# Cross-attention ahead of a mixture of experts: masking straight from PSUM, denominators from sums made on GpSimd, and a new order of the engines' work

**Profiler page.** One profiled execution on the slowest core, in us unless ns is written; L12 is line 12 of the kernel. 1 busy time (PEld: TensorE's weight loads), 2 busy tenths in 40 slices (PEclk: granted clock), 3 DMA queues, 4 the chain that ended last, 5 costly groups with the idle time before them and its releaser, 6 DMA issues. The chain is left out here.

```text
span 1875.6 us, 38477 instructions
## 1 busy us (share of the span) xinstructions
PE 1630.2 (87%) x11844; PEld 1350.0 (72%) x11845; DVE 1137.8 (61%) x1798; ACT 685.2 (37%) x1084; POOL 712.5 (38%) x892
## 2 busy tenths in 40 slices
PE   5888998989999974679948999999999999979992
PEld 4666776767777753669837888888888888868881
DVE  4777777777677763999713444444444444437775
ACT  4556666665666653111102222222222222221210
POOL 1444433443344333089212222222222222217776
PEclk9999999999999987789969999999999999999996
DMA  4465555455555555412235455655555556539987
GB/s 176 163 214 198 207 204 195 171 186 201 182 173 209 178 187 192 170 46 79 69 106 179 176 174 179 213 202 179 178 175 174 179 180 221 190 110 326 313 260 221
DMA packets 104906, 343.84 MB, mean 183 GB/s; under 512 B 12928, under 2 KB 14976, under 8 KB 99456
## 3 DMA queue, kind: packets, MB, share of 16 engines
q1 hardware_dynamic: 77600, 211.87, 31.9%
q0 software_dynamic: 27232, 131.09, 21.0%
HBM read 610.30 MB, written 132.12 MB: 396 GB/s over the span
## 5 line engine op out<-in xcount | busy, mean ns | idle before, releaser
L63 PE MATMUL up_ps<-expert_weights,rows_t 128*128 x1728 | 435.2, 401 | 10.6 <-issue 10.6
L63 PEld LDWEIGHTS up_ps<-expert_weights,rows_t 128*128 128x128 f32 x1728 | 316.6, 190 | 72.0 <-issue 11.0
L746 DVE TENSOR_TENSOR probs<-probs,bound 128x1024 f32<-128x1024 f32 x128 | 186.4, 1497 | 93.6 <-ACT probs L560 93.6
L1390 POOL DMA_INDIRECT rows<-xn_rows,token_of_place x144 | 145.9, 1013 | 222.9 <-PE rows_ps L1426 195.5
L1542 DVE TENSOR_TENSOR hidden<-up_ps,silu_g 128x256 f32<-128x256 f32 x144 | 61.2, 425 | 275.8 <-ACT silu_g L1512 275.8
L63 PE MATMUL down_ps<-expert_weights,hidden_t 128*128 x864 | 219.9, 390 | 1.0 <-DVE hidden_t L1546 1.0
L63 PEld LDWEIGHTS down_ps<-expert_weights,hidden_t 128*128 128x128 f32 x864 | 162.1, 188 | 34.8 <-issue 1.3
L1627 POOL DMA_INDIRECT picked_rows<-sorted_y,place_of x128 | 147.4, 1151 | 71.7 <-issue 38.7
L1512 ACT ACTIVATE silu_g<-up_ps 128x256 f32<-128x256 f32 x144 | 55.4, 385 | 324.4 <-PE up_ps L63 324.4
L301 POOL TENSOR_TENSOR expert_part_low<-expert_part,expert_part_high 128x1536 fp32r<-128x1536 f32 x36 | 142.2, 3949 | 71.4 <-ACT expert_part_high L599 71.4
L1502 ACT CAST rows_t<-rows_ps 128x512 fp32r<-128x512 f32 x144 | 84.5, 587 | 227.6 <-PE rows_ps L1426 227.6
(11 more groups left out here) (193 smaller groups left out, 2688.3 us busy)
## 6 DMA issues: line engine op xcount, KB each, us to landing
expert_weights<-weights_high POOLq DMA_DIRECT2D x144, 1536.0 KB
expert_weights<-weights_low POOLq DMA_DIRECT2D x144, 1536.0 KB
sorted_y<-result SPq DMA_DIRECT2D x144, 256.0 KB, 2.0
expert_part<-in_w_experts SPq DMA_DIRECT2D x36, 768.0 KB, 6.5
weights_high<-expert_part_high SPq DMA_DIRECT2D x36, 768.0 KB, 3.3
weights_low<-expert_part_low SPq DMA_DIRECT2D x36, 768.0 KB, 4.0
ctx_in<-in_ctx_t SPq DMA_DIRECT2D x16, 512.0 KB, 4.0
x_in<-in_x SPq DMA_DIRECT2D x16, 512.0 KB, 6.2
```

The lines of the kernel that those rows point to most:

```text
L63: instruction = nc.tensor.matmul(out, left, right, start=(first and n == 0 and k == 0), stop=(last and n == len(pairs) - 1 and k == 2))
L746: nc.vector.tensor_tensor(x, x, bound[:, st:st + 1, :].to_broadcast([P, 4, S]), ALU.min).then_inc(masked, 1)
L1390: pool.indirect_dma_start(rows[:, b % 4, :], None, xn2_rows, bass.IndirectOffsetOnAxis(ap=plan["token"][:, b:b + 1], axis=0), bounds_check ...
```

**Old kernel.**

| what | value |
|---|---|
| median of 3 runs | 1871.2 us (1869.38 to 1873.55) |
| profiled execution | 1877.24 us, span 1875.6 us |
| busy in the span | PE 1630.2 us (87%), DVE 1137.8 (61%), POOL 712.5 (38%), ACT 685.2 (37%) |
| from 400 to 700 us, inside attention | PE 265.59 us, DVE 217.99, ACT 189.75, POOL 120.30; granted clock 0.98 |
| from 700 to 780 us, end of attention and start of routing | PE 38.50 us, DVE 49.55; granted clock 0.68 |
| VectorE's mask minimum (L746) | 128 operations, 186.4 us, 1497 ns each |
| ScalarE's ReLU (L560) | 128 operations, 135.7 us, 1114 ns each |
| GpSimd's low half of an expert part (L301), 128 x 1536 | 36 operations, 142.2 us, 3949 ns each |

**Task.**

```
x: 16 x 256 x 512, ctx: 16 x 256 x 512, mask: 16 x 256 x 256, all matrices fp32, 16 heads of 32
def sparse_norm(scores, nbias):
    t = relu(scores + nbias[0]); t = t * t
    return t / (t.sum(-1, keepdims=True) + 1e-32)
def xattn(iQ, iK, mask):
    rq = iQ @ Wq.T;  rk, rv = split(iK @ Wkv.T)          # 16 heads
    scores = einsum('bqhd,bshd->bhqs', rq, rk) / sqrt(32)
    scores = where(mask, -1e32, scores)
    o = einsum('bhqs,bshd->bqhd', sparse_norm(scores, nbias), rv)
    return o @ Wo.T
x = x + xattn(layernorm(x), ctx, mask)
x = x + ffn(layernorm(x))       # 16 experts, top 4 of each token, and a shared expert
```

**Modification.**

- ReLU and mask become one operation of VectorE, which reads the scores from PSUM and takes the maximum with -nbias and the minimum with a bound that is now -nbias where the mask is set; ScalarE's square adds nbias. The scale moves into the queries' halves. The scores' banks are free once VectorE has masked.
- GpSimd adds the two key tiles of the squared scores, and TensorE multiplies only that sum by ones, in a step of its own (`denominators`), which stands later in its order than the product with the values. The division waits for both.
- The layer norm's normalisation and the bound move from VectorE to ScalarE, and GpSimd computes the shift -mean * rstd for it in two more small operations.
- The orders of ScalarE, VectorE and GpSimd change; expert parts are loaded into two buffers instead of one.
- The semaphores of the attention stage are kept and cleared in the routing stage.

The allocations, the loops over a last batch beyond the heads, the waits on constants and some preparation are left out here.

```diff
@@ -180,6 +191,14 @@
                 return 3 * i
             return 2 * i + 2 + (min(i - (B - 2), 2) if isinstance(i, int) and i >= B - 2 else 0)
 
+        def turn_of(i, n):
+
+            return ((nth_half(i) if isinstance(i, int) else 0) + n) % 2
+
+        def loads_of(i, n):
+
+            return (nth_half(i) + n) // 2 + 1 if isinstance(i, int) else i + 2
+
         def pick(ap, i, *more):
             if isinstance(i, int):
...
-            load_part(0, 0, 0)
+            load_part(0, 0, 0, 0)
+            load_part(0, 1, 1, 1)
 
             def body(i, back=True, ahead2=True, more=True):
+                count = len(halves(i))
                 split = [(*half, nth_half(i) + n) for n, half in enumerate(halves(i))]
+                after = halves(i + 1)[0:2] if not isinstance(i, int) or i + 1 < HEADS else []
+                ahead = [(*half, (nth_half(i) if isinstance(i, int) else 0) + n, nth_half(i) + n)
+                         for n, half in enumerate(halves(i) + after)][2:]
+                ahead = [(e, h, turn % 2, nth) for e, h, turn, nth in ahead] + [None] * (2 - len(after))
                 if ahead2:
                     load(x_in[:], pick(tokens, i + 2), xn_ready, ST * (i + 2), x_loaded)
                     load(ctx_in[:], pick(T["ctx_t"], i + 2), ctx_low, i + 2, ctx_loaded)
                 store_part(*split[0])
-                load_part(*split[1])
+                if ahead[0]:
+                    load_part(*ahead[0])
                 if back:
                     back_stores(i - 1, i)
                 else:
-                    at_least(sp, bound_ready, ST)
+                    at_least(sp, bound_ready, 1)
                 if more:
 
                     sp.dma_start(mask[:], pick(T["mask_t"], i + 1)).then_inc(mask_loaded, 16)
-                store_part(*split[1])
-                for half in split[2:]:
-                    load_part(*half)
-                    store_part(*half)
...
             pool.wait_ge(zeroed, 1)
             nc.gpsimd.affine_select(out=ident[:], in_=ident[:], compare_op=ALU.not_equal, fill=1.0, base=0,
                                     pattern=[[-1, P]], channel_multiplier=1).then_inc(ident_ready, 1)
-            pool.wait_ge(consts_made, 3)
-
-            def inverse_std(which, n, var, eps_ready, done):
+            pool.wait_ge(consts_made, 5)
+
+            def inverse_std(which, n, var, eps_ready, done, shift_done):
 
                 at_least(pool, var, ST * (n + 1))
                 nc.gpsimd.tensor_tensor(var_eps[:, which, :], mean_var[:, which, :, 1], eps[:],
                                         ALU.add).then_inc(eps_ready, 1)
-                at_least(pool, eps_ready, n + 1)
+                nc.gpsimd.tensor_tensor(minus_mean[:, which, :], zeros[:], mean_var[:, which, :, 0],
+                                        ALU.subtract).then_inc(eps_ready, 1)
+                at_least(pool, eps_ready, 2 * (n + 1))
...
+                                        ALU.mult).then_inc(shift_done, 1)
 
             def context_low(n):
                 at_least(pool, ctx_high, n + 1)
                 nc.gpsimd.tensor_tensor(ctx_t[:, 1, :, :], ctx_in[:], ctx_t[:, 0, :, :].bitcast(F32),
                                         ALU.subtract).then_inc(ctx_low, 1)
 
-            def expert_low(nth):
+            def expert_low(nth, turn):
                 at_least(pool, part_high_ready, nth + 1)
                 at_least(pool, part_stored, 32 * nth)
-                nc.gpsimd.tensor_tensor(part_low[:], part[:], part_high[:].bitcast(F32),
+                nc.gpsimd.tensor_tensor(part_low[:], part[:, turn, :], part_high[:].bitcast(F32),
                                         ALU.subtract).then_inc(part_low_ready, 1)
...
+                nc.gpsimd.tensor_tensor(pair_sum[:, c % 2, :, :], probs[:, c % 2, 0, :, :], probs[:, c % 2, 1, :, :],
+                                        ALU.add).then_inc(pairs_ready, 1)
+
             def body(i, back=True, next1=True, next2=True):
                 if next1:
                     context_low(i + 1)
-                expert_low(nth_half(i))
+                add_tiles(i, 0)
                 if back:
-                    inverse_std(1, i - 1, var2, eps2, rstd2)
+                    inverse_std(1, i - 1, var2, eps2, rstd2, shift2)
+                add_tiles(i, 1)
                 output_low(i, 0)
+                if next2:
+                    inverse_std(0, i + 2, var1, eps1, rstd1, shift1)
+                expert_low(nth_half(i), turn_of(i, 0))
+                add_tiles(i, 2)
                 output_low(i, 1)
-                if next2:
-                    inverse_std(0, i + 2, var1, eps1, rstd1)
-                expert_low(nth_half(i) + 1)
+                add_tiles(i, 3)
                 output_low(i, 2)
                 output_low(i, 3)
+                expert_low(nth_half(i) + 1, turn_of(i, 1))
                 for n in range(2, len(halves(i))):
-                    expert_low(nth_half(i) + n)
+                    expert_low(nth_half(i) + n, turn_of(i, n))
 
             context_low(0)
-            inverse_std(0, 0, var1, eps1, rstd1)
-            inverse_std(0, 1, var1, eps1, rstd1)
...
@@ -390,7 +425,7 @@
             def scores(i, c):
                 at_least(pe, q_ready, 2 * i + c // 2 + 1)
                 at_least(pe, k_ready, 2 * i + c // 2 + 1)
-                at_least(pe, positive, 8 * i + 2 * c)
+                at_least(pe, masked, 8 * i + 2 * c)
                 for st in range(ST):
                     tile = slice(st * P, (st + 1) * P)
                     for k, (left, right) in enumerate(((0, 0), (0, 1), (1, 0))):
@@ -406,15 +441,20 @@
                 at_least(pe, probs_ready, 8 * i + 2 * c + 2)
                 at_least(pe, v_ready, ST * (i + 1))
                 at_least(pe, o_ready, 4 * i + c)
-                for what in range(2):
-                    for st in range(ST):
-                        for j in range(4):
-                            h = 4 * c + j
-                            left = ones[:] if what else v_nat[:, st, h * HEAD_DIM:(h + 1) * HEAD_DIM]
-                            last = nc.tensor.matmul(av[32 * j:32 * j + 32, what, :], left, probs[:, c % 2, st, j, :],
-                                                    start=(st == 0), stop=(st == ST - 1), tile_position=(0, 32 * j),
-                                                    skip_group_check=True)
+                for st in range(ST):
+                    for j in range(4):
+                        h = 4 * c + j
+                        last = nc.tensor.matmul(av[32 * j:32 * j + 32, 0, :], v_nat[:, st, h * HEAD_DIM:(h + 1) * HEAD_DIM],
+                                                probs[:, c % 2, st, j, :], start=(st == 0), stop=(st == ST - 1),
+                                                tile_position=(0, 32 * j), skip_group_check=True)
                 last.then_inc(av_ready, 1)
+
+            def denominators(i, c):
+                at_least(pe, pairs_ready, 4 * i + c + 1)
+                for j in range(4):
+                    last = nc.tensor.matmul(av[32 * j:32 * j + 32, 1, :], ones[:], pair_sum[:, c % 2, j, :], start=True, stop=True,
+                                            tile_position=(0, 32 * j), skip_group_check=True)
+                last.then_inc(sum_ready, 1)
 
             def o_unit(j, t):
                 at_least(pe, o_low, 4 * (j + 1))
@@ -480,6 +520,7 @@
                 attend(i, 0)
                 if more:
                     q_unit(n, 0)
+                denominators(i, 0)
                 scores(i, 2)
                 if back:
                     xn2t_unit(j, 0, more)
@@ -487,6 +528,7 @@
                 attend(i, 1)
                 if back:
                     gate_unit(j, more)
+                denominators(i, 1)
                 scores(i, 3)
                 if more:
                     q_unit(n, 1)
@@ -495,9 +537,12 @@
                 attend(i, 2)
                 if more:
                     k_unit(n, 1)
+                denominators(i, 2)
                 attend(i, 3)
                 if more:
                     v_unit(n, 0)
+                denominators(i, 3)
+                if more:
...
                 at_least(act, v_done, ST * n)
                 copy(ctx_t[:, 0, :, :], ctx_in[:]).then_inc(ctx_high, 1)
 
+            def normalise(dst, src, which, n, shift_done, done):
+                at_least(act, shift_done, n + 1)
+                for t in range(ST):
+                    nc.scalar.activation(dst[:, t, :], src[:, t, :], ACT.Identity, bias=shift[:, which, t:t + 1],
+                                         scale=rstd[:, which, t:t + 1]).then_inc(done, 1)
+
+            def normalise1(n):
+                at_least(act, xn_turned, ST * n)
+                normalise(xn, x_in, 0, n, shift1, xn_ready)
+
+            def normalise2(j):
+                at_least(act, xn2_kept, 16 * j)
+                normalise(xn2, x1, 1, j, shift2, xn2_ready)
+
+            def make_bound(i):
+
```

(131 more changed lines are left out.)

49 lines of the change are left out of this document (26 added, 23 removed).

**Forecast.** TensorE was taken to set the pace: 36.0 us without waits plus 6.9 us of waits gives 42.9 us a pass, 1.15 us over 41.74. Over 14 passes that is +16 us on 1871: 1887 us, range 1860 to 1912.

**Outcome.** Change in run time: +3.5%.

The changed kernel takes 1938.5 us (median of 4 runs, 1937.25 to 1941.04) where the kernel before takes 1870.29 us beside it: a ratio of 1.0349, with a 95% interval of 1.033 to 1.0367. It is 68 us slower. The profiled execution has a span of 1937.4 us, against 1875.6 us before. That is 61.8 us more; the profiled execution of the kernel before took 1877.24 us, some 6 us over its median.

A forecast was written before the change was run, and what follows sets the result against it.

The forecast's parts named there:

- the new waits: TensorE in a steady pass: waits of 2.7, 1.3, 2.5 and 0.4 us created by the new order, together 6.9 us.
- the first wait: TensorE ahead of the second product with the values: 1.3 us for the division, the keys' low half also coming late.
- the second: TensorE ahead of the fourth scores: some 2.5 us until VectorE's third masking, behind a division, queries and moments, frees the banks.
- The two old gaps: TensorE's waits of 0.55 us for VectorE's low halves and 1.49 us for ScalarE's copies: should close, another 2.0 us saved.
- The work without waits: TensorE in a steady pass: near 36 us, with half of the 4.0 us of products with ones saved.
- The other side: Attention: masking straight from PSUM without ReLU lets VectorE run early, scores never wait; 40.4 us a pass, 1852 us; faster 0.28.

**Why the prediction was wrong, point by point.**

The forecast was 1887 us with 1912 us as the upper end; the kernel took 1938.5. The direction and the new waits were right. What failed is the price of a wait and the count of the passes: the low clock behind the waits was put at nothing, and the early passes were taken for steady ones.

**The main cause.** The change issues the products with ones as a step of their own, behind a projection, so the division that needs them starts late, and with one bank for numerators and denominators the next product with the values waits for the division. Moving only this step to right behind the product with the values, with GpSimd's sums kept, brought the kernel from 1938.5 to 1864.9 us, 0.4% faster than before the change, and a steady pass from 45.61 to 41.14 us. Those 4.5 us are the wait of 2.96 us, 2.1 us of low clock and 0.5 us of work, less 1.0 us that the output projection waits longer. With the products with ones inside the product again and no sums on GpSimd it took 1869.2 us. Both of these kernels mask from PSUM, and the faster has GpSimd's sums, so these two are not what made the changed kernel slower than the one before; the order on TensorE is. Masking from PSUM was not run alone, and what it gives or costs is open.

**What the change was made for brought nothing.** With the sums TensorE has 1.7 us less to do in a pass than with all products with ones inside the product (1.44 us for a group instead of 1.86), yet a steady pass took 41.14 and 41.23 us: its waits were 1.7 us longer. In both, VectorE's division and masking, and then the mask's transfer, set when TensorE can go on.

**The waits were right.** The prediction listed 1.3, 2.5, 2.7 and 0.4 us of new waits in a steady pass, 6.9 us; the trace shows 1.12, 2.50, 2.96 and 0.37 us, 6.95 together. Most of its reasons held too: with the denominators early and the division of group 0 ahead of the keys' low half, the first wait went and the second fell to 1.54 us. One did not. The keys' low half (401.33 us) was to be late behind GpSimd's steps of the layer norm, but those were done at 396.15 us; it stood behind ScalarE's squares and normalisation, which run from 397.07 to 400.83 us. With the denominators alone moved early the first wait was 1.25 us, no shorter, so their place was not what held it. The two old gaps closed as forecast.

**The work without waits was 36.6 us, not 36.0.** The prediction took half of the 4.0 us a pass of the products with ones as saved, 2.0 us. In the trace before, one group's product with values and ones takes 1.86 us from its start to that of the next work (414.50 to 416.36 us); after it is 1.00 us (413.48 to 414.48) and 0.57 us (401.05 to 401.62), 1.57 together. Four times 0.29 is 1.2 us saved. Right behind the product with the values the two take 1.44 us, so a step of its own costs 0.13 us of the saving. The prediction also left out a wait of 0.20 us ahead of the second product with the values, and so counted it as work: 36.0 + 0.8 - 0.2 is 36.6.

**The step that failed: a wait was priced at its own length.** The 42.9 us of the prediction were work and waits alone, with nothing for slower work behind a wait. Behind the wait of 2.96 us TensorE's granted clock was 0.67 to 0.71, a mixture of 1.2 and 2.4 GHz, for about 5 us, and the work there took about 1.55 us longer; this happened in 9 of the 11 steady passes. In 6 of the 11 it happened behind the wait of 2.50 us: the queries' projection took 4.5 to 4.6 us instead of 3.1. Added up, 23.0 us in eleven passes, 2.1 us a pass, where the waits added 3.0. Before the change one steady pass in eleven had such a stretch, behind a wait of 1.49 us, and lost nothing by it. With 18 products of a constant tile issued into the wait of 2.96 us, their results thrown away, the clock stayed at 1.00, the projection behind it took 3.06 or 3.07 us in every steady pass, and the kernel was 18 us faster. The transfers are not the cause: beside that projection the DMA share was 1.01, more than the 0.61 beside the slow one. The Trainium skill, on its page "TensorE: Matmul & The Clock Gate", section "HAM oscillation — how this bites in real kernels", describes this as a cost paid anew at each wait, with the work behind the wait starting at the low rate. This trace agrees in part: it was paid behind 15 of the 22 waits of 2.50 and 2.96 us in the steady passes, about 1.55 us each time, and in 9 of the 15 the work right behind the wait (0.98 us for scores, 1.07 us for the product) was still as quick as ever, and only what followed was slow.

The steady pass then adds up: 41.74 - 1.2 (products with ones) + 3.0 (waits of 6.95 us, where the pass before had 0.55, 0.20, 1.49 and 1.73, 3.97 together) + 2.1 (clock) = 45.6 us, against 45.61 measured. The 42.9 us of the prediction lack the clock's 2.1 and the 0.6 of the work.

**The early passes were not looked at.** The prediction multiplied a steady pass by 14. But the first two passes (and the last two) handle three expert parts instead of two. GpSimd made the second part's low half behind the outputs' low halves, that is behind the last, late division; ScalarE then stood 7.90 us for its store at the head of the next pass, and two passes took 55.1 and 54.6 us, against 47.8 and 47.7 before. Making that low half earlier, and nothing else, took 25 us off the kernel. Ahead of them the stretch up to the first output projection grew by 9.7 us, which the prediction did not count at all. 4.9 us of it stand before the first scores: ScalarE now normalises the first tokens before it copies the queries' weights (15.65 us instead of 11.17), VectorE makes the keys' first low half behind those weights' low half, and TensorE waits 4.50 us for it where it waited 1.49; its next 24 products take 5.28 us where they took 3.10. No run moved this.

**Where the missing time lies.** The stretches grew by 61.8 us, the forecast was 16. Of the 46 us between them, 30 are in the eleven steady passes (23.0 of them the low clock, 7 the work) and 22 in what comes before; the last two passes gave 6 us back.

**GpSimd was judged rightly.** The prediction put its sums at 2.6 us each, within their slack; they take 2.39 us. Where the denominators followed at once, the steady pass shown had no wait for them; with the division of group 0 moved forward too there was one, of 0.29 us.

**The other side.** The strongest case for a faster kernel was that masking without ReLU would let VectorE run early enough for the scores never to wait, at 40.4 us a pass and 1852 us. The change's own orders hold VectorE back; with two of them mended the kernel came to 1854.1 us at 40.27 us a pass, and still waited 1.54 us for the masking. That this is so near to the 40.4 and 1852 us is chance, as those stood for a pass without that wait.

What stays open: the early low half on GpSimd was not run together with the early denominators and division, so it isn't shown how far the gains add up. The mask's late transfer, which then set the end of the pass, was not moved. And the same wait is followed by a low clock in one pass and not in the next; what decides it is not shown.

**What to carry to other kernels.**

When a product is split in two to save TensorE work, look at who waits for the second half and how many buffers lie between: with one bank, the result must be ordered as early as its inputs allow, and other work put behind it rather than ahead. Work taken off TensorE is worth nothing while it waits for another engine: look first at what it would wait for. Price a new wait of TensorE at its length plus, as a chance, the slow work behind it, here about 1.55 us each time; a longer duration and a granted clock under 1.00 in the rows behind a wait show it. It is lost only where no later wait takes it up. Count the passes that differ from the steady one by themselves: here the stretches ahead of the steady passes held over a third of the loss, and one order that costs nothing in the steady passes cost 25 us.

**What the runs showed of the hardware.**

How long a wait is does not by itself tell whether a lower clock follows. These are counts over the eleven steady passes of each kernel, by the duration of the work behind the wait:

| kernel | wait | passes with slower work behind it |
|---|---|---|
| before | 1.49 us | 1 |
| changed | 2.50 us | 6 |
| changed | 2.96 us | 9 |
| changed, denominators right behind the product with the values | 2.50 us | 0 |
| the same, division of group 0 earlier too | 1.51 to 1.90 us | 5 |

Adding work to TensorE in the wait of 2.96 us made the kernel 18 us faster.

VectorE's masking became steady. Before, the minimum read two tiles from SBUF; the view of the tile from 300 to 700 us gives its least, median and longest time in ns:

```profile
L746 DVE TENSOR_TENSOR probs<-probs,bound x76: 1190/1218/3546, 305.7 to 698.0; 128x1024 f32<-128x1024 f32 x76
```

and after the change, reading one of them from PSUM:

```profile
L792 DVE SCALAR_TENSOR_TENSOR probs<-attend_scores,minus_nbias,bound x70: 1274/1276/1285, 304.1 to 686.2; 128x1024 f32<-128x1024 f32 x70
```

It does more in each operation, GpSimd beside it is busier than before, and yet the longest fell from 3.5 to 1.3 us. GpSimd's low half of an expert part fell from 3949 to 3494 ns as well; before, in the pass from 387.92 us, the one that started under a running masking took 4.64 us (417.27 us), and two maskings that started under a running low half took 3.73 us instead of 2.32 (396.51 us), while that low half took 3.51 us. The Trainium skill, on its page "GPSIMD Engine Reference", section "1. Specifications", says that GpSimd shares its SBUF interfaces with VectorE and contends with VectorE instructions that have two SBUF inputs; these times agree with it, though no run here changed the source of the masking alone.
